# Graph layer: one-hot matrix stationary in the step matmuls, aggregates turned by TensorE

**Profiler page.** How to read it: one execution, slowest core, us unless ns; L and a number is a source line. 1 busy time by engine, 2 the same in 40 slices (tenths; PEclk the granted TensorE clock), 3 DMA queues, 4 the chain that set the end, 5 groups by cost and what they waited for, 6 DMA issues and landing times.

```text
span 3645.0 us, 71322 instructions
## 1 busy us (share of the span) xinstructions
PE 3143.2 (86%) x18778; PEld 2804.7 (77%) x18778; DVE 2264.4 (62%) x6102; ACT 818.7 (22%) x1575; POOL 2075.0 (57%) x2825
## 2 busy tenths in 40 slices
PE   0069998777899999998989999899999989999987
PEld 0047787666888888887878889798888878888775
DVE  4745565766676666667666666766666676666422
ACT  0022232100022222222222222222222222222333
POOL 0056666777776666666666666666666666666000
PEclk9999999888999999999999999999999999999999
DMA  6368888877888787878878787787878778787522
GB/s 195 120 201 279 288 292 286 250 237 240 262 277 261 224 277 234 260 239 247 260 233 270 236 254 239 240 270 240 270 227 260 240 239 277 227 271 228 182 93 78
DMA packets 647516, 865.75 MB, mean 238 GB/s; under 512 B 63831, under 2 KB 524197, under 8 KB 646816
## 3 DMA queue, kind: packets, MB, share of 16 engines
q1 hardware_dynamic: 511092, 550.00, 47.8%
q0 software_dynamic: 95776, 262.27, 24.3%
q10 hardware_dynamic: 40140, 47.81, 3.9%
HBM read 552.23 MB, written 316.84 MB: 238 GB/s over the span
## 4 chain that ended last, share of the span: by engine, by line
PE 66%; DVE 15%; issue 10%; DMA 5%; SPq 1%; DVEq 1%; POOL 1%; ACT 1%; ACTq 0%; POOLq 0%
PE PS L1726 65%; DVE steps L1344 6%; DMA steps<-normed_nodes,steps 3%; DVE steps L1305 1%; DVE steps L1233 1%; DVE feed L1040 1%; PE PS L1795 1%; DVE lnr L1040 1%; SPq L416 1%; DMA mixbuf<-in_x_dram 1%; POOL steps L769 1%; DMA steps<-edge_records,colc 1%; PE PS L1833 0%; DVE h_low L1040 0%; DVE feed L1654 0%
## 5 line engine op out<-in xcount | busy, mean ns | idle before, releaser
L769 POOL DMA_INDIRECT steps<-normed_nodes,steps x1968 | 1954.3, 993 | 1045.6 <-POOL hold L767 395.6
L1344 DVE SCALAR_TENSOR_TENSOR steps<-steps,PS 128x256 f32<-128x256 f32 x1968 | 942.2, 479 | 1013.1 <-PE PS L1726 968.7
L1726 PE MATMUL PS<-steps 128*128 128x128 f32 x7872 | 1184.4, 287 | 204.3 <-DVE steps L1344 90.6
L1726 PEld LDWEIGHTS PS<-steps 128*128 128x128 f32 x7872 | 1068.9, 198 | 299.5 <-issue 107.1
L958 ACT ACTIVATE feed<-PS,bnc 128x512 f32<-128x512 f32 x416 | 322.1, 774 | 719.7 <-PE PS L1726 719.7
L1726 PE MATMUL PS<-bases_s,feed 128*128 128x256 f32 x1664 | 442.1, 409 | 0.0
L1726 PEld LDWEIGHTS PS<-bases_s,feed 128*128 128x128 f32 x1664 | 415.4, 334 | 5.4
L1305 DVE TENSOR_TENSOR steps<-steps 128x512 f32<-128x512 f32 x495 | 339.5, 686 | 0.0
L1726 PE MATMUL PS<-w_one,feed 128*128 128x256 f32 (+1 forms) x1028 | 315.0, 435 | 5.3 <-issue 5.3
L957 ACT ACTIVATE h_high<-PS,bnc 128x512 fp32r<-128x512 f32 x208 | 161.7, 778 | 561.9 <-PE PS L1726 555.7
L1726 PE MATMUL PS<-x1t_high,split_in 128*128 128x512 f32 x832 | 275.0, 454 | 0.0
(11 more groups left out here) (211 smaller groups left out, 2867.6 us busy)
## 6 DMA issues: line engine op xcount, KB each, us to landing
step_sums<-steps SPq DMA_DIRECT2D x492, 512.0 KB
split_in<-expert_split SPq DMA_DIRECT2D x104, 1024.0 KB
feed<-step_sums SPq DMA_DIRECT2D x416, 128.0 KB
steps<-step_types SPq DMA_DIRECT2D x126, 256.0 KB
steps<-normed_nodes,steps POOLq DMA_INDIRECT x1968
mixbuf<-mix_hidden SPq DMA_DIRECT2D x53, 256.0 KB
w_zero<-in_L_ffn_Wo_dram SPq DMA_DIRECT2D x52, 256.0 KB
w_one<-in_L_ffn_Wo_dram SPq DMA_DIRECT2D x52, 256.0 KB
```

Of the source, the lines that this page charges most:

```text
L769: pool.indirect_dma_start(out=ring[:, k, :], out_offset=None, in_=xnD, in_offset=bass.IndirectOffsetOnAxis(ap=idxc[:, u, k:k + 1], axis=0) ...
L1344: dve.scalar_tensor_tensor(acc[:, k % ACCR, :], acc[:, (k - 1) % ACCR, :], keepc[:, k:k + 1], PS[:, a:a + C], ALU.mult, ALU.add).then_inc( ...
L1726: return pe.matmul(o, a, b, start=start, stop=stop)
```

**Starting point.**

| what | value |
| --- | --- |
| profiled execution, its own time | 3646.79 us |
| its span in the trace | 3645.0 us |
| TensorE matmuls busy | 3143.2 us (86%), 18778 records |
| TensorE weight loads busy | 2804.7 us (77%) |
| VectorE busy | 2264.4 us (62%) |
| ScalarE busy | 818.7 us (22%) |
| GpSimd busy | 2075.0 us (57%) |
| step matmuls, 128 wide | 7872 records, 1184.4 us busy, 204.3 us idle before them |
| base products, 256 wide | 1664 records, 442.1 us busy |
| experts' third layer, half of it, 256 wide | 832 records, 212.8 us busy |
| chain that ended last | TensorE 66%, VectorE 15%, issue 10%, DMA 5% |

**Task.**

```python
xn = _layernorm(x)                                   # 6250 x 256
weight = jnp.einsum('rb,bio->rio', w_comp, bases)    # 32 relations from 8 bases
xw = jnp.einsum('ni,rio->nro', xn, weight)
msg = xw[src, rel_type] * norm
gnn = relu(segment_sum(msg, dst, 6250))
x = x + gnn + mix(xn)
x = x + ffn(_layernorm(x))                           # 8 experts, 3 layers each
```

**Modification.** In a step the one-hot matrix is now the stationary operand and the gathered rows move, 256 wide in one matmul; before, each half of the rows was stationary and the one-hot matrix moved, in two matmuls. The sums therefore come out with (destination, basis) on the partitions. So in the preparation TensorE transposes the loaded sums, four groups at a time and each half of the features by itself, into two banks that the experts use too, and ScalarE copies them into an order in which each basis is contiguous. The aggregate buffer is loaded in two halves of four groups.

```diff
+PART = ((12, 13), (4, 5))
-        at_in = ffn(2 * 8 * C).rearrange("p (u h g n) -> p u h g n", u=2, h=KH, g=8)
+        at_in = ffn(8 * C).rearrange("p (u g n) -> p u g n", u=2, g=4)
+        agg = ffn(8 * C).rearrange("p (h b n) -> p h b n", h=KH, b=BASES)
...
-            def load_agg(b, j, sup):
-                u = j % 2
-                sp.load(lregs, last_row[0:1, bass.ds((sup * SUP + j) * 8, 8)])
-                wait_apart(sp, "b_mm", LEAD + SUP * b + j - 1)
-                for g in range(8):
+            def load_agg(b, j, u, sup):
+                sp.load(lregs, last_row[0:1, bass.ds((sup * SUP + j) * 8 + 4 * u, 4)])
+                if not (isinstance(b, int) and b == 0 and j == 0):
+                    wait_apart(sp, "b_part", LEAD + 4 * (SUP * b + j) + 2 * u - 2)
+                for g in range(4):
                     t = sp.snap(lregs[g], min_val=0, max_val=ITERS * UN)
-                    sp.dma_start(at_in[:, u, :, g, :], stepD[bass.ds(t, 1), :, :].rearrange("a p (h n) -> p (a h) n", h=KH)
+                    sp.dma_start(at_in[:, u, g, :], stepD[bass.ds(t, 1), :, :].rearrange("a p n -> p (a n)")
                                  ).then_inc(sem(f"at_in{u}"), 16)
...
                     if prep and i == 0 and k == 4:
                         kept(it0 if it0 is not None else ITERS)
-                        load_agg(b, 0, s[2])
+                        load_agg(b, 0, 0, s[2])
                     if prep and i == 0 and k == 8:
-                        load_agg(b, 1, s[2])
-                    if prep and i in (1, 2) and k == 13:
-                        load_agg(b, i + 1, s[2])
+                        load_agg(b, 0, 1, s[2])
+                    if prep and i + 1 in COMB[1:] and k == 14:
+                        load_agg(b, COMB.index(i + 1), 0, s[2])
+                    if prep and i in COMB[1:] and k == 0:
+                        load_agg(b, COMB.index(i), 1, s[2])
...
+            def agg_part(b, j, u, h):
+                act.wait_ge(sem("b_part"), LEAD + 4 * (SUP * b + j) + 2 * u + h + 1)
+                if u == 0 and h == 0:
+                    act.wait_ge(sem("b_mm"), LEAD + SUP * b + j)
+                act.copy(agg[:, h, :, u * P // 2:(u + 1) * P // 2],
+                         bank(B_L + h).rearrange("p (n b) -> p b n", b=BASES)).then_inc(sem("b_agg"), 1)
...
+                    for u in range(2):
+                        if prep and i + 1 - u in COMB and k - 1 in PART[u]:
+                            agg_part(b, COMB.index(i + 1 - u), u, PART[u].index(k - 1))
...
-                for h in range(KH):
-                    a = slot(k) + h * P
-                    last = mm(PS[:, a:a + P], ring[:, k, h * P:(h + 1) * P], sel)
-                last.then_inc(sem("mm_done"), 1)
+                mm(PS[:, slot(k):slot(k) + C], sel, ring[:, k, :]).then_inc(sem("mm_done"), 1)
...
+            def turn_part(b, j, u, h, fed, e):
+
+                n = SUP * b + j
+                if h == 0:
+                    pe.wait_ge(sem(f"at_in{u}"), 64 * (n + 1))
+                pe.wait_ge(sem("b_agg"), LEAD + 4 * n + 2 * u + h - 1)
+                if fed is not None:
+                    pe.wait_ge(sem(f"f_h{2 - u}"), LEAD + 2 * EXPERTS * fed + 2 * e + h + 1)
+                for g in range(4):
+                    last = pe.transpose(bank(B_L + h, g * P, (g + 1) * P), at_in[:, u, g, h * P:(h + 1) * P], ident[:, :])
+                last.then_inc(sem("b_part"), 1)
...
             def combine(b, j, part):
 
                 if part == 0:
-                    pe.wait_ge(sem(f"at_in{j % 2}"), 128 * (2 * b + j // 2 + 1))
+                    pe.wait_ge(sem("b_agg"), LEAD + 4 * (SUP * b + j) + 4)
                     pe.wait_ge(sem("b_r"), LEAD + SUP * b + j)
                     pe.wait_ge(sem("b_xt"), LEAD + SUP * b + j // 2 * 2)
-                agg = at_in[:, j % 2, :, :, :].rearrange("p h g (n b) -> p h (g n) b", b=BASES)
                 for a in range(2 * part, 2 * part + 2):
                     for h in range(KH):
-                        last = mm(bank(B_ONE, P, P + C), agg[:, h, :, a], bases_s[:, a, h, :],
+                        last = mm(bank(B_ONE, P, P + C), agg[:, h, a, :], bases_s[:, a, h, :],
                                   a == 0 and h == 0, a == BASES - 1 and h == KH - 1)
...
                             if r in (0, 1):
+                                if prep and e in COMB:
+                                    pe.wait_ge(sem("b_agg"), LEAD + 4 * (SUP * b + COMB.index(e)) + r + 1)
                                 first(fed, e, r)
                             if r in (9, 10):
+                                if prep and e in COMB:
+                                    pe.wait_ge(sem("b_agg"), LEAD + 4 * (SUP * b + COMB.index(e)) + r - 9 + 3)
                                 second(fed, e, r - 9)
...
+                    for u in range(2):
+                        if prep and i + 1 - u in COMB and k in PART[u]:
+                            turn_part(b, COMB.index(i + 1 - u), u, PART[u].index(k), fed, i)
```

More of the change, by code:

```diff
@@ L343, in gps_layer @@
             "pe": ("m1_kv", "m1_acc", "m1_w1", "m1_query", "m2_w1", "m2_wm", "m2_w2", "m2_tm", "m2_tn", "m2_msg",
-                   "coef_mm", "fld_tp", "f_l1", "f_l2", "f_l3", "b_mm", "b_tp", "r_lg"),
+                   "coef_mm", "fld_tp", "b_part", "f_l1", "f_l2", "f_l3", "b_mm", "b_tp", "r_lg"),
             "dve": ("m1_k", "m1_q", "m1_plus", "m1_low", "m2_z", "m2_sum", "m2_mo", "m2_base", "coef_ready",
@@ L347, in gps_layer @@
             "act": ("m1_xt", "m1_parts", "m1_v", "m1_hid", "m1_qparts", "m2_n1", "m2_nt", "m2_h", "table_cp",
-                    "b_xt", "x_high", "f_h1", "f_h2", "r_exp"),
+                    "b_agg", "b_xt", "x_high", "f_h1", "f_h2", "r_exp"),
         }
@@ L511, in _ @@
             oregs = [sp.alloc_register(f"super{k}") for k in range(2)]
-            lregs = [sp.alloc_register(f"last{k}") for k in range(8)]
+            lregs = [sp.alloc_register(f"last{k}") for k in range(4)]
             def keep_steps(it, k):
@@ L829, in _ @@
                               ).then_inc(sem("bases_in"), 16)
-            act.wait_ge(sem("bn_tp"), 1)
-            act.copy(bnc[:, :, :].rearrange("p a e -> p (a e)"), bank(3, 0, 8 * EXPERTS)).then_inc(sem("bnc_ready"), 1)
+            act.wait_ge(sem("count_sum"), 3)
+            act.copy(bnc[:, :, :].rearrange("p a e -> p (a e)"), bank(3, 0, 8 * EXPERTS)).then_inc(sem("act_set"), 1)
             with act.Fori(0, SB // 4) as i:
@@ L905, in _ @@
             act.activation(lnr[:, :, 1], ones[:, 0:2], ACT.Sqrt).then_inc(sem("act_set"), 1)
-            act.wait_ge(sem("act_set"), 1)
+            act.wait_ge(sem("act_set"), 2)
             def root(n, name, which):
@@ L1754, in _ @@
                                     ident[0:2 * EXPERTS, 0:2 * EXPERTS])
-            last.then_inc(sem("bn_tp"), 1)
+            last.then_inc(sem("count_sum"), 1)
             with pe.Fori(0, SB // 4) as i:
@@ L1772, in _ @@
             pe.wait_ge(sem("w_in"), 16 * 18)
-            pe.wait_ge(sem("bnc_ready"), 1)
+            pe.wait_ge(sem("act_set"), 1)
             pe.wait_ge(sem("table_cp"), LEAD + SB)
@@ L1867, in _ @@
             pe.wait_ge(sem("m1_qparts"), LEAD + 2 * TILES)
-            pe.wait_ge(sem("act_set"), 1)
+            pe.wait_ge(sem("act_set"), 2)
             def mix_msg(n):
```

**Estimate beforehand.** The prediction took TensorE, busy 474 of 500 us, to bound the kernel in the blocks. It summed 3645 + 40 (aggregates) + 350 (late loads) - 80 (other waits) = 3955 us and predicted 3950 us, range 3760 to 4110.

**After the run.** New time over old: 1.151, so slower.

The changed kernel takes 4198.25 us (median of eight runs, 4190.23 to 4205.84), the kernel before 3647.44 us on the same chips: a ratio of 1.151, 95% interval 1.1494 to 1.1526. The change costs 551 us. The profiled execution took 4187.47 us, and its span is 4185.7 us.

A forecast was written before the change was run, and what follows sets the result against it.

The forecast's parts named there:

- the landing of the loads: Aggregate loads for TensorE's step 12: estimated to land 3 us after their last issue, behind a 1 MB weight load.
- The loads are late, three times in each of 13 blocks: SyncE issues first halves of tiles two to four at step 14, after step 11's accumulation; TensorE wants them at step 12.
- Nine microseconds a wait, 350 us: TensorE stands 9 us for aggregate loads, three times in each of 13 blocks: 350 us, the main term.
- 80 us given back by other waits: TensorE's waits for gathers and VectorE, in its 5% idle time, vanish behind the stall: 80 us back.
- The wide steps bring nothing: Steps' matmuls: 0.45 us narrow, 0.44 us wide; same columns move, weight loads already hidden, so no gain.
- The busy time, which would have promised 170 us: Steps, rival: wide records save 170 us by busy time, loads land with little stall, 3560 us; chance of faster 0.08.
- Turning costs 40 us net: Aggregates on TensorE: 832 transposes add 92 us, base products with contiguous weights give some 50 us back; net 40 slower.

**Why the prediction was right in its direction and too small.**

The main cause: the change issues the loads of the aggregates so late that TensorE stands waiting for them. With nothing but the issue of these loads moved earlier, the changed kernel took 3646.24 us instead of 4198.25, against 3647.97 for the kernel before; TensorE's idle time in front of the transposes fell from 527.9 to 11.3 us.

The step of the prediction that failed is the size of the wait, above all the landing of the loads: put at 3 us behind their last issue, it took 8.4 us on average. The prediction's sum had 350 us for these waits, 80 us taken off for other waits that vanish behind them, and 40 us more work on TensorE: 310 us. The spans show 528 us of idle time in front of the transposes, 63 us less idle time elsewhere, and 76 us more busy time: 541 us.

- *The loads are late, three times in each of 13 blocks.* Right in the 12 blocks with steps, and read from the order of the programs: SyncE reaches step 14, where it issues the first half of a tile's aggregates, only after VectorE has accumulated step 11, and TensorE wants the data at step 12. All 36 of these waits are in the trace. The 13th block has no steps, and its three waits took 3.1, 6.4 and 3.1 us.
- *Nine microseconds a wait, 350 us.* This is the term that was mis-sized. The 33 waits of the second to twelfth block took 14.1 us on average, in three parts. The first load began 3.4 us after TensorE was ready (2.1 had been forecast). The four took 2.4 us to issue (4.0 forecast, from a stretch of eight loads in the kernel before; there the median of one is 543 ns, and with the changed kernel's whole rows it is 338 ns). But the landing took 8.4 us after the last issue. The prediction's 3 us for it were an estimate worked out from nothing, and the shortest of these 33 landings was 6.5 us. In the 13th block, behind the same 1 MB weight load but without stores and gathers, 5.2 to 5.4 us passed from the first load's start to TensorE's; in the other blocks 10.7.

  What the landing was made of: in one wait, at 2419.2 to 2432.4, SyncE's queue held a 512 KB store, 256 KB of step types, 1 MB of weights, 256 KB of hidden sums and the 512 KB of the loads, about 2.6 MB, and the gathers another 1 MB: the DMA moved 3.7 MB in it at 267 GB/s, near the most that any of 40 slices of the span shows (291). With the loads moved ahead of the weights and the hidden sums the kernel took 4056.77 us, 141 us less, and the landing 5.9 us. So these 1.25 MB made 2.5 us of it, half of the some 5 us that they would take at 267 GB/s; late issue and other traffic made up the rest of the wait. The page "DMA: Bandwidth & Descriptors" of the Trainium skill, in "Queues, rings and completion order", says that each DMA engine consumes a ring's descriptors in order; the 2.5 us that the landing fell by when less stood ahead agrees, but doesn't prove it alone.
- *What the wait does to the clock.* Not in the sum at all. After the waits whose stretches were read TensorE ran at a granted clock of 0.50 to 0.51 for 3.4 us or more, so that four transposes took 1.09 us in place of 0.60. Of the changed kernel's TensorE busy time 57 us are gone once the loads come early (3218.8 to 3162.1 us), and the mean granted clock of the execution rises from 0.91 to 0.96. An estimate from 36 waits, each followed by 3.4 us at half clock, is 61 us.
- *80 us given back by other waits.* Right in kind, too large: outside the transposes TensorE's idle time shrank by 63 us, and 31 of these are also gone when the loads come in time and there is no stall (501.8 us of idle time before, 470.9 then). So only some 32 us vanished behind the stall.
- *The wide steps bring nothing.* Nearly right: turned round alone, in the kernel before, they gave 15 us (ratio 0.996, 0.9942 to 0.9978). The distance of starts, 0.45 us for a step of narrow records and 0.44 for one of wide records, told this: the difference, over 1968 steps, is some 20 us. The busy time, which would have promised 170 us, did not. The page "TensorE: Matmul & The Clock Gate" of the Trainium skill, in "Back-to-back issue gap", gives 262 cycles for an isolated matmul 256 wide and 134 for one 128 wide. At 2.4 GHz the first is 0.109 us, an estimate from the page's figure; the fp32 records here stand 0.22 us apart at 256 wide, twice that, and the measurement decides. What agrees is that the distance goes by the columns that move (0.11 us at 128 wide), and these stay the same when two halves become one.
- *Turning costs 40 us net.* Near in TensorE's work, too much in time. Against the kernel with only the steps turned round, the one with transposes, contiguous base products and early loads is busy for 47 us more on TensorE (3114.8 to 3162.1), and its span is 21 us longer (3622.9 to 3644.3). The base products fell from 442.1 to 392.9 us, as forecast (50 less), and the transposes stand 0.11 us apart as forecast (four in 0.44, 2447.19 to 2447.63). Together with what the wide steps gave, which had not been counted, the whole change then leaves the time within 0.24% of the kernel before (ratio 0.9995, interval 0.9976 to 1.0013).

Together, changed kernel against the one with early loads: 517 us less idle time in front of the transposes and 57 us less busy time make 573; the spans differ by 541 us, and the other 32 us are other waits of TensorE that come back once the stall is gone.

**What to carry to other kernels.**

When a change moves the use of a buffer, look at where in its own program the issuing engine stands when it comes to the load, and what it must wait for first: here the load was issued behind the results of step 11 and wanted at step 12, so it was late however short it might be. Don't put the landing at a bare latency: count the bytes under way in all queues and the rate of that stretch (in one wait here the DMA moved 3.7 MB at 267 GB/s in 13.8 us). The bytes ahead in the load's own queue are not the whole answer: with 1.25 MB fewer ahead the landing fell by 2.5 us. And after one late load is put right, look for the next: with only the first halves loaded an iteration earlier the kernel still took 3814.71 us, with 142 us of waits, now for the second halves.

**What the runs showed of the hardware that was not expected.**

- The wait costs more than its length: after 13.2 us of standing idle TensorE was granted 0.51 of its clock for 3.4 us and 1.00 after it. With the first halves loaded an iteration earlier it was the same after waits of 7.14 and 3.60 us: a granted clock of 0.50, and four transposes in 1.11 us.
- A 256-wide fp32 stream was slower with strided weights: from the start of eight base products to the start of the next work pass 2.02 us with strided weights in the kernel before (2408.81 to 2410.83), and 1.73 us with contiguous ones in the changed kernel (2416.83 to 2418.56).
- Loads of whole 1 KB rows issued faster than loads of two 512-byte halves: a median of 338 against 543 ns on SyncE's queue.
- Four loads of 128 KB landed 8.4 us after their last issue behind a store, weights and hidden sums and beside gathers, and 5.9 us after it with the weights and hidden sums behind them (means of 33 waits each).
